# First attention of a graph network kernel: V as weights in column halves, units of a head pair and half the queries

## The edit

The unit of work is now two heads and half of the queries (256). V stands as weights of 128 x 64, and the two heads of a unit write the two halves of the output's rows, with 256 queries as columns, so the outputs come out turned. They lie in KB, and HH and the turns `OT` are no longer used for them. The inverse sums of a unit (128 x 4) are turned (`IT`), then spread over the rows and queries by two matmuls with a 0/1 matrix `pick` (`IB`), both in ring places; ScalarE copies both out and VectorE multiplies. The spreading of unit u stands in the step u + 2 of TensorE, ScalarE's copies of `IT` and `IB` in its steps u + 2 and u + 3, and the multiplication in VectorE's step u + 3. Steps 8 and 9 hold what is left. ScalarE takes three and VectorE five of the eight turned blocks of two units. The turns of the adjacency move behind the first `X1T` of the second layer and are copied by ScalarE; the two reductions to counts move behind the last `ALPHA` and the last `V2`. Other lines only adapt counts of semaphores.

```diff
+TURNED_BY = ["DADA", "DDAD"]
+
+
+def rows_of(u):
+    return [(u // 2 * 2 + j % 2, u % 2 * 2 + j // 2) for j in range(NB)]
...
-    for h in range(H):
-        for b in range(NB):
-            add("PT", (h, b), "AD"[b % 2])
-        if 2 <= h < 2 + NB:
-            add("AD", (h - 2,), "D")
-    for b in range(NB):
-        add("OT", (b,), "A")
+    for u in range(NU + 2):
+        for j in range(NB if u < NU else 0):
+            add("PT", (u, j), TURNED_BY[u % 2][j])
+        if 1 <= u <= NU:
+            add("IT", (u - 1,), "A")
+        if u >= 2:
+            add("IB", (u - 2,), "A")
...
+        for k in range(0 if b else NB):
+            add("AD", (k,), "A")
...
-        probsT = [XT, WA[:, 2, :, :]]
+        probsT = [w.rearrange("p k n -> p (k n)").rearrange("p (i k n) -> p i k n", i=2, n=UN)
+                  for w in (XT, WA[:, 2, :, :])]
+        attended = KB
...
+        pick = sb("pick", [NB, 2, P])
...
+        inverse_rows = hf[0:NB, 1536:1536 + 3 * P].rearrange("p (s n) -> p s n", s=3)
+        inverse_wide = hf[:, 1024:1024 + 2 * UN].rearrange("p (s n) -> p s n", s=2)
...
+        def outputs_of(u):
+            return bank[u % NB][:, u // NB * UN:(u // NB + 1) * UN]
...
+            link(pool.memset(pick[:, :, :], 0.0))
+            pool.affine_select(out=pick[:, :, :], in_=pick[:, :, :], compare_op=ALU.not_equal, fill=1.0, base=0,
+                               pattern=[[-2, 2], [-1, 2], [0, HD]], channel_multiplier=1).then_inc(pick_ready, 1)
...
-            def exp0(h, b):
-                k = h * NB + b
-                act.wait_ge(row_max, k + 1)
-                act.activation(probs[:, k, :], probs[:, k, :], ACT.Exp, bias=nmax[:, k:k + 1], scale=-1.0,
-                               accum_out=row_sums[:, k:k + 1]).then_inc(exp_done, 1)
-
-            for b in range(NB):
-                exp0(0, b)
-            for h in range(H):
-                for b in range(NB):
-                    if h + 1 < H:
-                        exp0(h + 1, b)
-                    if b % 2 == 0:
-                        if b == 0 and h >= 2:
-                            act.wait_ge(head_done, h - 1)
-                        turned(("PT", h, b), probsT[h % 2], b)
-            for b in range(NB):
-                turned(("OT", b), XT, b)
+            def exp0(u, j):
+                h, b = rows_of(u)[j]
+                k, row_ = h * NB + b, u * NB + j
+                act.wait_ge(row_max, row_ + 1)
+                act.activation(probs[:, k, :], probs[:, k, :], ACT.Exp, bias=nmax[:, row_:row_ + 1], scale=-1.0,
+                               accum_out=row_sums[:, row_:row_ + 1]).then_inc(exp_done, 1)
+
+            def take_turned(u, j):
+                if u >= 2:
+                    act.wait_ge(pair_out, u - 1)
+                evac(("PT", u, j), probsT[u % 2][:, j % 2, :, j // 2 * P:(j // 2 + 1) * P],
+                     src=lambda t: t[:, :].rearrange("p (k n) -> p k n", k=NB))
+
+            def take_inverse(u):
+                evac(("IT", u), inverse_rows[:, u % 3, :], src=lambda t: t[0:NB, 0:P])
+
+            def widen_inverse(u):
+                if u >= 2:
+                    act.wait_ge(attended_ready, u - 1)
+                evac(("IB", u), inverse_wide[:, u % 2, :], src=lambda t: t[:, 0:UN])
+
+            for j in range(NB):
+                exp0(0, j)
+            for u in range(NU):
+                for j in range(NB):
+                    if u + 1 < NU:
+                        exp0(u + 1, j)
+                    if j == 0 and u >= 2:
+                        take_inverse(u - 2)
+                    if j == 1 and u >= 3:
+                        widen_inverse(u - 3)
+                    if TURNED_BY[u % 2][j] == "A":
+                        take_turned(u, j)
+            for u in range(NU, NU + 2):
+                take_inverse(u - 2)
+                widen_inverse(u - 3)
+            widen_inverse(NU - 1)
...
+            for k in range(NB):
+                evac(("AD", k), A_DS[:, k, :])
...
-            def row_least(h, b):
-
-                k = h * NB + b
+            def row_least(u, j):
+
+                h, b = rows_of(u)[j]
+                k, row_ = h * NB + b, u * NB + j
                 dve.tensor_tensor_reduce(out=probs[:, k, :], in0=probs[:, k, :], in1=B_DS[:, b, :],
                                          scale=-1.0, scalar=3.0e38, op0=ALU.add, op1=ALU.min,
-                                         accum_out=nmax[:, k:k + 1]).then_inc(row_max, 1)
+                                         accum_out=nmax[:, row_:row_ + 1]).then_inc(row_max, 1)
+
+            def take_bias(b):
+                wait_full(dve, ("BD", b))
+                dve.tensor_copy(B_DS[:, b, :], bank_of(("BD", b))[:, :]).then_inc(dve_emptied, 1)
+
+            def take_turned(u, j):
+                if u >= 2:
+                    dve.wait_ge(pair_out, u - 1)
+                wait_full(dve, ("PT", u, j))
+                dve.tensor_copy(probsT[u % 2][:, j % 2, :, j // 2 * P:(j // 2 + 1) * P],
+                                bank_of(("PT", u, j))[:, :].rearrange("p (k n) -> p k n", k=NB)).then_inc(dve_emptied, 1)
+
+            def invert_sums(u):
+                own = slice(u * NB, (u + 1) * NB)
+                dve.wait_ge(exp_done, (u + 1) * NB)
+                dve.reciprocal(inverse_sums[:, own], row_sums[:, own]).then_inc(inverse_done, 1)
+
+            def take_attended(u):
+                n = slice(u % 2 * UN, (u % 2 + 1) * UN)
+                dve.wait_ge(pair_out, u + 1)
+                wait_emptied(dve, ("IB", u))
+                dve.tensor_tensor(attended[:, u // 2, n], outputs_of(u), inverse_wide[:, u % 2, :],
+                                  ALU.mult).then_inc(attended_ready, 1)
 
             wait_emptied(dve, ("S", H - 1, NB - 1))
...
-            dve.wait_ge(exp_done, H * NB)
-            link(dve.reciprocal(inverse_sums[:, :], row_sums[:, :]))
-            by_row = inverse_sums[:, :].rearrange("p (h b) -> p b h", b=NB)
-            for b in range(NB):
-                dve.wait_ge(out_full, b + 1)
-                dve.tensor_tensor(HH[:, b, :].rearrange("p (h d) -> p h d", h=H),
-                                  bank[b][:, :].rearrange("p (h d) -> p h d", h=H),
-                                  by_row[:, b, :].rearrange("p (h d) -> p h d", d=1).broadcast_to([P, H, HD]),
-                                  ALU.mult).then_inc(out_taken, 1)
+            wait_emptied(dve, ("BD", 0))
+            for j in range(2):
+                row_least(0, j)
+            take_bias(1)
+            wait_emptied(dve, ("BD", 1))
+            for j in range(2, NB):
+                row_least(0, j)
+            take_bias(3)
+            wait_emptied(dve, ("BD", 2))
+            wait_emptied(dve, ("BD", 3))
+            for u in range(NU):
+                for j in range(NB):
+                    if u + 1 < NU:
+                        row_least(u + 1, j)
+                    if j == 1 and u >= 3:
+                        take_attended(u - 3)
+                    if TURNED_BY[u % 2][j] == "D":
+                        take_turned(u, j)
+                invert_sums(u)
+            for u in range(NU - 3, NU):
+                take_attended(u)
...
+            dve.wait_ge(count_built, 1)
+            link(dve.tensor_reduce(cnt_s[:, :], A_SD[:, :, :], AX.X, ALU.add))
+            link(dve.reciprocal(rc[:, 0, :], cnt_s[:, :]))
...
+            wait_emptied(dve, ("AD", NB - 1))
+            link(dve.tensor_reduce(cnt_d[:, :], A_DS[:, :, :], AX.X, ALU.add))
+            link(dve.tensor_scalar(cnt_d[:, :], cnt_d[:, :], 1.0, None, ALU.max))
+            link(dve.reciprocal(rc[:, 1, :], cnt_d[:, :]))
...
-            for h in range(H + 1):
-                if h < H:
-                    for b in range(NB):
-                        pe.wait_ge(exp_done, h * NB + b + 1)
-                        turn(("PT", h, b), lambda k: cols(probs, h * NB + b, k))
-                if h == 0:
-                    continue
-                if 2 <= h < 2 + NB:
-                    pe.wait_ge(count_built, 1)
-                    turn(("AD", h - 2), lambda k: cols(A_SD, k, h - 2))
-
-                g = h - 1
-                if g == 0:
+            def turn_inverse(u):
+                pe.wait_ge(inverse_done, u + 1)
+                nc.tensor.transpose(claim(("IT", u))[0:NB, 0:P], inverse_sums[:, u * NB:(u + 1) * NB],
+                                    ident[:, :]).then_inc(ring_full, 1)
+
+            def spread_inverse(u):
+                wait_emptied(pe, ("IT", u))
+                wide = claim(("IB", u))
+                for b in range(2):
+                    last = nc.tensor.matmul(wide[:, b * P:(b + 1) * P], pick[:, b, :], inverse_rows[:, u % 3, :],
+                                            start=True, stop=True)
+                last.then_inc(ring_full, 1)
+
+            def pair_product(u):
+                for j in range(NB):
+                    wait_emptied(pe, ("PT", u, j))
+                if u >= NB:
```

(100 more changed lines are left out.)

## What the kernel has to compute

```python
bias = jnp.full((n, n), NEG).at[diag, diag].set(0.0).at[dst, src].set(edge_weight)
q, k, v = jnp.split(x @ Wqkv.T + bqkv, 3, axis=-1)      # 8 heads of 64 features
scores = jnp.einsum('hnd,hmd->hnm', q, k) / np.sqrt(64) + bias[None, :, :]
attn = jax.nn.softmax(scores, axis=-1)
out = jnp.einsum('hnm,hmd->hnd', attn, v).transpose(1, 0, 2).reshape(n, 512)
h = layer_norm(x + out @ Wo.T + bo, g1, beta1)
h = layer_norm(h + (h @ W1.T + b1), g2, beta2)
...
# second layer: beta = x @ wn is summed over each node's edges and divided by their number
gamma = segment_sum(beta[dst], src) / counts[:, None]
```

## Baseline

| | before |
|---|---|
| median of 3 runs | 497.63 us (495.53 to 499.75) |
| profiled execution, its own time | 499.74 us |
| its span | 498.0 us |
| TensorE matmuls busy | 457.5 us (92%) |
| VectorE busy | 312.1 us (63%) |
| ScalarE busy | 186.7 us (37%) |
| chain that ended last, by engine | PE 67%, DVE 24%, ACT 3%, issue 3% |
| of the chain, `product` (L1252) | 35% |
| of the chain, attention products (L1431) | 6% |
| of the chain, turns (L1258) | 5% |

### Its profile

The page is one execution under the profiler, slowest core; times in us unless marked ns, Lnnn a source line. Parts: engine busy times, 40 slices in busy tenths (PEclk is TensorE's granted clock), DMA queues, the critical chain, the costliest instruction groups (busy, mean ns, idle before and its releaser), DMA issues.

```text
span 498.0 us, 6852 instructions
## 1 busy us (share of the span) xinstructions
PE 457.5 (92%) x2185; PEld 278.8 (56%) x2185; DVE 312.1 (63%) x652; ACT 186.7 (37%) x361; POOL 136.1 (27%) x151
## 2 busy tenths in 40 slices
PE   5999999998779999999999999788798999999995
PEld 2532366665659998444444447666454787444442
DVE  7789999989878785679025201697999300464115
ACT  3489567665358763112101013433242232002010
POOL 4099044433451026000003600463630440000000
PEclk9999999999798999999999999998999999999998
DMA  7800000000053008162500020000003100000002
GB/s 254 291 0 1 1 3 0 2 3 0 2 201 140 1 2 305 42 245 86 147 0 0 1 84 0 1 0 1 0 1 106 64 0 1 0 1 0 1 0 84
DMA packets 13601, 25.80 MB, mean 52 GB/s; under 512 B 896, under 2 KB 1280, under 8 KB 13568
## 3 DMA queue, kind: packets, MB, share of 16 engines
q1 hardware_dynamic: 13568, 25.38, 14.6%
HBM read 24.33 MB, written 1.05 MB: 51 GB/s over the span
## 4 chain that ended last, share of the span: by engine, by line
PE 67%; DVE 24%; ACT 3%; issue 3%; DVEq 1%; DMA 0%; POOL 0%; POOLq 0%; ACTq 0%
PE ring L1252 35%; PE banks L1431 6%; PE ring L1258 5%; DVE G L1203 4%; DVE G L1197 4%; DVE HH L902 3%; DVE G L1214 3%; PE banks L1371 3%; PE ring L1545 3%; PE banks L1545 3%; PE ring L1290 2%; PE ring L1529 2%; DVE X L884 2%; DVE W_SD L928 2%; PE ring L1341 2%
## 5 line engine op out<-in xcount | busy, mean ns | idle before, releaser
L1252 PE MATMUL ring<-G,WA 128*128 128x512 f32 x160 | 70.3, 594 | 1.5 <-ACT WA L576 0.9
L1252 PEld LDWEIGHTS ring<-G,WA 128*128 128x128 f32 x160 | 29.8, 190 | 36.8 <-issue 35.4
L468 POOL TENSOR_TENSOR A_SD<-A_SD,HH 128x128 f32 x64 | 32.8, 512 | 56.3 <-ACT HH L636 48.3
L1371 PE MATMUL banks<-RB,WB 128*128 128x128 f32 x256 | 45.4, 304 | 0.0
L590 ACT ACTIVATE sd<-mv,eps 128x1 f32<-128x1 f32 x32 | 9.4, 294 | 82.4 <-DVE mv L1052 82.4
L504 POOL TENSOR_TENSOR RB<-X,vec 128x512 f32<-128x512 f32 x8 | 10.0, 1272 | 100.8 <-DVE X L1074 72.0
L1078 DVE TENSOR_TENSOR HH<-ring,RB 128x512 f32<-128x512 f32 x10 | 6.9, 692 | 48.6 <-PE ring L1252 48.6
L1197 DVE TENSOR_REDUCE G<-ring 128x256 f32<-128x2048 f32 x8 | 18.3, 2292 | 29.9 <-PE ring L1529 29.8
L576 ACT ACTIVATE WA<-ring 128x512 f32<-128x512 f32 x40 | 23.1, 592 | 37.1 <-PE ring L1258 37.1
L1371 PEld LDWEIGHTS banks<-RB,WB 128*128 128x128 f32 x256 | 37.0, 205 | 0.0
L543 POOL TENSOR_TENSOR G<-G 128x1024 f32<-128x1024 f32 x7 | 16.5, 2354 | 53.9 <-ACT G L715 35.9
(11 more groups left out here) (201 smaller groups left out, 918.0 us busy)
## 6 DMA issues: line engine op xcount, KB each, us to landing
WA<-in_wqkv SPq DMA_DIRECT2D x2, 1024.0 KB, 8.6
WB<-in_wo SPq DMA_DIRECT2D x2, 1024.0 KB, 6.7
WC<-in_w SPq DMA_DIRECT2D x2, 1024.0 KB, 7.7
G<-in_w SPq DMA_DIRECT2D x1, 2048.0 KB, 11.5
G<-in_w SPq DMA_DIRECT2D x2, 1024.0 KB, 6.7
WA<-in_xT SPq DMA_DIRECT2D x4, 256.0 KB, 5.3
WA<-in_wqkv SPq DMA_DIRECT2D x4, 256.0 KB, 5.5
vec<-in_g SPq DMA_DIRECT2D x4, 256.0 KB, 8.7
```

Source lines behind the costliest of these rows:

```text
L468: pool.tensor_tensor(win, win, cnt_g[:, q, :, :], ALU.add).then_inc(group_added, 1)
L1252: last = nc.tensor.matmul(t[:, :], lhs(k), rhs_(k), start=(k == 0), stop=(k == n_k - 1))
L1371: last = nc.tensor.matmul(weights, src_wide[:, slot_, q, :, j], weight_hot[:, slot_, q, :, j], start=False, stop=(j == 1), skip_group_chec ...
```

## Measured

The edit cost 1.7% of the run time.

| | before | after |
|---|---|---|
| median on the same chip | 497.96 us (4 runs) | 506.33 us (505.29 to 507.23, 4 runs) |
| ratio to before, with its 95% interval | | 1.0171 (1.0119 to 1.0222) |
| span of the profiled execution | 498.0 us | 503.4 us |
| TensorE matmuls busy | 457.5 us | 451.3 us |
| output projection starts | 195.96 us | 197.62 us |

The change made the kernel 1.7% slower, though TensorE has 6.2 us less to do. The two traces differ by 5.4 us in span, 1.7 us of it ahead of the output projection and 4.0 us between `X1T` and `BETA` (1.28 us became 5.28 us); the rest of the kernel gives back 0.3 us. The medians differ by more, 8.4 us, because the profiled execution of before was the slowest of its four (499.74 us) and that of after the fastest of its four (505.29 us). So about 3 us of the medians' difference are not in these two traces.

A forecast was written before the change was run, and what follows sets the result against it. The prediction took TensorE to set the attention stage's pace before the change and VectorE next. It summed 497.6 - 6.5 (earlier projection) + 1.5 (moved turns) = 492.6, stated as 492.4 us, between 486.5 and 499.

The forecast's parts named there:

- The product with V as weights: Attention stage: V as weights in two side-by-side column halves, 1.95 us a product instead of 3.52 us.
- The work that TensorE saves: Attention stage: eight units in place of eight heads save 8 x (3.52 - 1.95) = 12.6 us of TensorE's work.
- Steps 3 to 6: Attention stage: about 5.8 us each, VectorE setting the pace and its scaling waiting about 1.2 us for ScalarE's widening.
- The output projection starts 6.5 us earlier: End of the attention stage: with the new steps and the shorter end, the projection's start comes 6.5 us earlier.
- the shorter end: End of the attention stage: last spread, widening and scaling partly hidden by first output projections; within the 6.5 us.
- The moved adjacency turns: Behind X1T: the turns and their evacuations, behind ScalarE's two square roots, cost about 1.5 us.
- The reductions of the counts: The moved count reductions fall into VectorE's idle time; no separate cost given.
- The rival, TensorE's clock at its lower level: TensorE, partly idle each step, drops to half speed, also in part of the projection: 503 us; slower by over 1%: 0.13.

## Afterwards

### Why the prediction was wrong

The prediction was 492.4 us, faster by 1%; measured were 506.33 us, slower by 1.7%. The main cause is not the new form of the product but two places in ScalarE's order, each of which keeps a PSUM ring place full that TensorE, in its fixed order, has to claim. With these two places altered and nothing else, the changed kernel took 496.92 us, 0.4% less than the kernel before. In what follows a step is the stretch from one unit's product with V to the next unit's, and a unit is two heads with half of the queries.

- *The product with V as weights takes 1.95 us instead of 3.52 us.* Right: 1.88 us in the chain of waits. The Trainium skill, "TensorEngine Tiling (Array Packing)", section "When to Use Tiling", names this swap for a moving side of 64 columns, with two column tiles; the trace agrees: the form is faster here, 3.52 us became 1.88 us.
- *The work that TensorE saves is 12.6 us.* This term was mis-sized. Turning and spreading the inverse sums was left out of the sum. They take 0.11 and 0.64 us a unit in the chain, 6.0 us for eight units, so nearly half of the saving is spent on them.
- *Steps 3 to 6 take about 5.8 us, because VectorE, which sets the pace, waits 1.2 us for the widening, ScalarE's copy of the spread inverse sums.* This is the step that failed most. VectorE's wait is there (1.22 us), but it is not what holds the step, and the step takes 6.5 us. The turn of a unit's fourth block claims the ring place of the spread sums, which ScalarE empties by the widening, and the widening stood behind the exponential of the second row minimum. Pair product, spreading and the next unit's first turn come behind that fourth turn in TensorE's order, and VectorE's second row minimum behind the copy of that first turn. So all of them form one loop: 1.88 + 0.64 + 0.60 us on TensorE, 0.69 + 0.60 us on VectorE, the exponential and the widening on ScalarE, 0.63 us for the fourth turn, with the hand-overs 6.5 us. With nothing but the widening moved ahead of that exponential, these steps took about 5.1 us and the kernel 500.11 us, 0.2% over before instead of 1.7%, which is 7.5 us less. With VectorE's wait taken away alone (the scaling behind the last copy) the step stayed at 6.5 us and the kernel at 1.2% over before, where the change as it is had 1.6%; the overlap of the intervals leaves open whether that small difference is real.
- *The output projection starts 6.5 us earlier.* It started 1.66 us later (197.62 against 195.96 us), and at 195.86 us in a second profile of the same kernel, without the one fall of the clock. Besides the long steps, the shorter end did not come: from the last product's end to the projection it takes 1.75 us, spread, widened and scaled, as the four turns and scalings took 1.75 us before.
- *The moved adjacency turns cost about 1.5 us behind X1T, the first turn of the second layer.* This term was mis-sized. The mechanism was named, copies behind ScalarE's two square roots, but the first product behind X1T started 4.0 us later against it: the copies stand behind both square roots, and I had read the time of the first. Before the change the first ran at 227.26 us and the second, which follows VectorE's norms of a later block, at 229.90 us. Alone on the kernel before, with the 1.84 us that they free in the attention, these moves made it 0.8% slower (4.1 us). With the four copies ahead of the square roots the change took 502.94 us, 0.8% over before instead of 1.7%. Of the delay that was left, 0.85 us was a second claim, for the place that VectorE empties after the last product of the first layer.
- *The reductions of the counts fall into VectorE's idle time.* Nothing in the traces speaks against it: from the end of the first product behind X1T to the end of the span it took 267.5 us before and 267.0 us after.
- *The rival, TensorE's clock at its lower level, with 503 us.* It is part of the loss and not the main cause, though its time is nearer to the measured one. The 6.5 us steps stand in traces with a granted clock of 1.00 throughout 163 to 186 us. In the first profiled execution of the change one product with V took 3.41 us instead of 1.88 us, with a granted clock of 0.57 in 172 to 176 us, so for the most part at the lower level of 1.2 GHz. Behind X1T such falls cost 1.5 to 1.7 us in three of five profiles.

With both orders altered the kernel took 496.92 us, 0.4% less than before. By the traces the projection then starts 5.7 us earlier than before, 3.8 us of it from the new attention form (190.28 against 194.12 us with the adjacency moved alone) and 1.84 us from the adjacency's absence, and 2.1 us are given back between the first turn of the second layer and the first product behind it.

### What to carry to other kernels

When engines share buffers in one fixed order, each new entry is a new claim: list for every entry who empties the place that it takes and what stands ahead of that emptying in that engine's program, then follow the loop through all engines until it closes; its length is the least time of a step, whatever the busy times say. Put copies that free a shared place ahead of work that waits for something else, such as an exponential or a square root. Price the small helpers of a new form, and when work is moved, look at the last wait ahead of its consumer at the new place and not the first.

### What the runs showed of the hardware

TensorE's clock fell to its lower level behind a wait of less than 2 us, in some executions only. Five profiles, two of them of the change as it is, have a wait of about 1.9 us in front of the first `BETA` product, the first product of the second layer, and one of 0.85 us shortly ahead of it. That product took 3.67 us in two of them and 5.17, 5.27 and 5.37 us in three. The timeline of the change as it is, profiled a second time:

```profile
230.95 5.17 PE L1309 MATMUL ring<-G,WA 128*128 128x512 f32 x8 [1.87 <-ACT WA L598]
```

and its table of engines there (columns: stretch, length, busy PE, PEld, DVE, ACT, POOL, clock, DMA share, GB/s):

```profile
226.00:230.00 4.00, 2.23 (x19) 1.76 (x17) 3.89 (x10) 0.90 (x2) 0.00 (x0) 1.00 0.72 230
230.00:234.00 4.00, 3.05 (x4) 1.52 (x5) 1.63 (x3) 2.24 (x5) 0.00 (x0) 0.57 0.08 32
```

In 226 to 230 us TensorE was busy for 2.23 us, and in the next 4 us the granted clock was 0.57. The same happened at the product with V in the attention stage: in 169 to 172 us TensorE was busy for 1.4 us in both profiles of the change, and in the 4 us behind that the granted clock was 0.57 in one and 1.00 in the other.

The Trainium skill, "TensorE: Matmul & The Clock Gate", section "A second HAM failure mode: psum-queue depth-cycling", tells of a bf16 kernel in which frequent short idle times between groups of matmuls make the clock swing between its two levels. These traces, of an f32 kernel, agree, with the swing in three of five profiles.

Such falls also spread the times of one and the same kernel. The first four runs of the change took about 505.4 us twice and 507.2 us twice, and its two profiles are of executions of 505.29 and 507.18 us. By the end of the first `BETA` product the slower one was still 0.3 us ahead. It fell behind in the second attention, where one group of products took 3.69 us instead of 2.05 us, with a granted clock of 0.66 in 342 to 347 us. What makes the clock fall in one execution and not in the next is not shown.
